# Two rows of maxima per head group issued from ScalarE's DMA queue instead of SyncE's

## What was changed

SyncE no longer loads the rows of maxima. ScalarE issues the same two DMAs per unit on its own queue: the first pair ahead of its first copy of the convolution, and the pair of unit m+1 in turn 15 of unit m, behind what it does at the end of turn 14 (`after_turn`) and ahead of the exponentials of turn 15. The waits on the semaphores and the tiles are the same.

```diff
--- before.py
+++ after.py
@@ -593,13 +593,6 @@
                         sp.wait_ge(s_xd, 16 * (j - 1))
                         sp.dma_start(xhl[:, :, :, :], xn_d[j - 2]).then_inc(s_xin, 16)
 
-                    def max_rows(m):
-                        g = m % HG
-                        for r, src in ((96, mhi), (97, mlo)):
-                            sp.wait_ge(s_ms, 2 * m + r - 95)
-                            sp.dma_start(qs[r:r + 1, g, :, :].rearrange("o h n -> o (h n)"),
-                                         src[:, g, :]).then_inc(s_mrow[g], 16)
-
                     def store_out(m, c):
                         i, g = divmod(m, HG)
                         sp.wait_ge(s_yo, m * CH + c + 1)
@@ -623,7 +616,6 @@
                         stack_rows(sp, m)
                     store_parts(2)
                     store_parts(3)
-                    max_rows(0)
                     for n in range(CONV_AHEAD):
                         load_toe(n + TR)
                     for m in range(NM):
@@ -637,8 +629,6 @@
                                 store_out(m - 1, 1)
                             if k == 10 and m + HG < NM:
                                 store_qk(sp, m + HG)
-                            if k == 14 and m + 1 < NM:
-                                max_rows(m + 1)
                             if k == 15 and m + 1 < NM:
                                 store_out(m, 0)
                             if k == 9 and m == NM - 3:
@@ -841,12 +831,22 @@
                             qk_high(1, w // 2)
 
                     act.wait_ge(s_xd, 32)
+                    def max_rows(m):
+                        g = m % HG
+                        for r, src in ((96, mhi), (97, mlo)):
+                            act.wait_ge(s_ms, 2 * m + r - 95)
+                            act.dma_start(qs[r:r + 1, g, :, :].rearrange("o h n -> o (h n)"),
+                                         src[:, g, :]).then_inc(s_mrow[g], 16)
+
+                    max_rows(0)
                     for n in range(CONV_AHEAD):
                         conv_evac(n)
                     for m in range(NM):
                         for k in range(TURNS):
                             if m or k:
                                 after_turn(*divmod(m * TURNS + k - 1, TURNS))
+                            if k == 15 and m + 1 < NM:
+                                max_rows(m + 1)
                             if m * STEPS + k >= RP:
                                 weights_free(m * STEPS + k)
                             for h in range(HQ):
```

## The program it belongs to

```python
def _L0_conv_ref(x, ...):
    qkv = _bn(_conv(x, qkv_w), ...)          # 1x1 convolution, batch norm
    # split in 4 areas of 1024 pixels, 8 heads of 32 channels
    attn = jnp.einsum('bhdn,bhdm->bhnm', q, k) * scale
    attn = jax.nn.softmax(attn, axis=-1)
    out = jnp.einsum('bhdm,bhnm->bhdn', v, attn)
    pe = _bn(_conv(v_img, pe_w, pad=3, groups=C), ...)   # 7x7, depthwise
    return _bn(_conv(out + pe, proj_w), ...)

x = x + _L0_conv_ref(_gn(x), ...)            # layer 0
x = x + _L1_conv_ref(_gn(x), ...)            # layer 1: deformable 3x3 convolution
```

## Where the time went without the edit

| | us |
|---|---|
| median of 3 runs | 930.07 |
| lowest and highest | 921.46, 941.65 |
| the profiled execution's time | 923.33 |
| its span on the slowest core (904.8 to 921.5 over the cores) | 921.5 |
| TensorE matmuls busy | 747.4 (81%) |
| VectorE busy | 621.8 (67%) |
| GpSimd busy | 612.3 (66%) |
| ScalarE busy | 500.4 (54%) |

### One profiled run, no edit

How to read it: one execution, slowest core, us unless ns; L and a number is a source line. 1 busy time by engine, 2 the same in 40 slices (tenths; PEclk the granted TensorE clock), 3 DMA queues, 4 the chain that set the end, 5 groups by cost and what they waited for, 6 DMA issues and landing times. The chain is left out here.

```text
span 921.5 us, 15235 instructions; the slowest of 8 cores (904.8 to 921.5 us)
## 1 busy us (share of the span) xinstructions
PE 747.4 (81%) x5772; PEld 319.0 (35%) x5772; DVE 621.8 (67%) x955; ACT 500.4 (54%) x912; POOL 612.3 (66%) x275
## 2 busy tenths in 40 slices
PE   1597999999999999999997989691277666768766
PEld 0264333333343333433332323250133333324333
DVE  6599777777777776877663386812476676667865
ACT  1352677777787777777676665130243333334432
POOL 1570689999999999999999364100765585556750
PEclk8699899999999999999999899886598898879989
DMA  7347467968767787797987594089999899899992
GB/s 234 112 140 204 143 192 177 256 219 217 231 192 217 226 219 209 208 224 237 239 260 212 168 261 147 13 211 249 316 344 315 279 272 304 252 312 319 315 321 81
DMA packets 66672, 208.44 MB, mean 226 GB/s; under 512 B 8092, under 2 KB 25756, under 8 KB 56360
## 3 DMA queue, kind: packets, MB, share of 16 engines
q1 hardware_dynamic: 45864, 131.97, 50.1%
q0 software_dynamic: 20736, 75.51, 25.4%
HBM read 177.54 MB, written 29.78 MB: 225 GB/s over the span
## 5 line engine op out<-in xcount | busy, mean ns | idle before, releaser
L882 DVE TENSOR_REDUCE nmx<-ring 128x2 f32<-128x1024 f32 x256 | 301.1, 1217 | 108.0 <-PE ring L1141 107.9
L855 ACT ACTIVATE probs<-ring 128x512 f32<-128x512 f32 x512 | 315.2, 709 | 64.5 <-PE ring L1163 59.8
L1534 POOL DMA_INDIRECT arena<-gather_table,idc x144 | 157.3, 1092 | 141.4 <-DVE sm L1620 61.3
L694 POOL TENSOR_TENSOR psum<-probs 128x2048 f32<-128x2048 f32 x42 | 216.0, 5144 | 49.9 <-ACT probs L855 49.9
L1654 PE MATMUL pac<-smt,wds 128*128 128x512 f32 x288 | 148.9, 665 | 36.6 <-ACT smt L1549 33.1
L694 POOL TENSOR_TENSOR psum<-psum,probs 128x2048 f32<-128x2048 f32 x28 | 155.2, 5544 | 5.1 <-POOL psum L694 4.1
L1163 PE MATMUL ring<-q_stack,k_stack 98*128 98x512 f16 x512 | 137.2, 389 | 2.0 <-DVE nmx L882 1.9
L1549 ACT COPY smt<-ptr 128x512 f32<-128x512 f32 x72 | 41.9, 583 | 148.1 <-PE ptr L1666 77.6
L1606 DVE SCALAR_TENSOR_TENSOR arena<-arena,wtc 128x256 f32<-128x256 f32 x144 | 63.9, 480 | 84.8 <-ACT arena L1559 52.4
L1177 PE MATMUL acc<-probs,v_odd_pairs 128*32 128x512 f32 x896 | 119.8, 607 | 0.2 <-ACT yo L804 0.2
L1666 PE MATMUL ptr<-cst,sm 128*128 128x128 f32 x288 | 46.2, 288 | 67.1 <-DVE sm L1620 55.9
(11 more groups left out here) (193 smaller groups left out, 616.0 us busy)
## 6 DMA issues: line engine op xcount, KB each, us to landing
toep<-toe SPq DMA_DIRECT2D x61, 1024.0 KB, 7.0
gather_table<-probs SPq DMA_DIRECT2D x16, 512.0 KB, 8.7
q_stack<-queries_keys SPq DMA_DIRECT2D x24, 256.0 KB, 9.1
k_stack<-queries_keys SPq DMA_DIRECT2D x24, 256.0 KB, 11.1
probs<-xr SPq DMA_DIRECT2D x4, 1024.0 KB, 13.0
queries_keys<-qk_high SPq DMA_DIRECT2D x8, 512.0 KB, 7.9
queries_keys<-qk_low SPq DMA_DIRECT2D x8, 512.0 KB, 8.9
conv_of_values<-conv_out SPq DMA_DIRECT2D x16, 256.0 KB, 7.6
```

Of the source, the lines that this page charges most:

```text
L694: gp.tensor_tensor(total, part[0] if x == 1 else total, part[x], ALU.add).then_inc(s_add, 1)
L855: act.activation(pr[:, (m * STEPS + k) % RP, h, :], ring[:, S_BANK[m, n] % RING_BANKS, :], ACT.Exp, scale=1.0 / WS ** 2).then_inc(s_e, 1)
L882: dve.tensor_reduce(nmx[:, g, :, c].rearrange("p (h t) -> p h t", t=NT)[:, h:h + 2, t], ring[:, b:b + 2, :], AX.X, ALU.max, negate=True).t ...
L1534: gp.indirect_dma_start(gat[:, r, :, :].rearrange("p q c -> p (q c)"), None, tab, bass.IndirectOffsetOnAxis(ap=idc[:, e, u:u + 1], axis=0) ...
```

## On the chip

New time over old: 1.0354, so slower.

With the rows of maxima on ScalarE's queue in turn 15 the kernel takes 962.19 us (median of 10 runs) against 931.49 us before, 30.7 us more. The ratio is 1.0354, with a 95% interval of 1.0302 to 1.0406. The range of the prediction, 924 to 951 us, doesn't hold it.

The account below looks back on a forecast made before the run. The prediction took TensorE to bound the attention stage and added 1 us of waiting at each of seven handovers, 7 us on 930, for 937 us; range 924 to 951 us in 8 of 10 cases.

Parts of the forecast that it names:

- TensorE bounds the stage: Attention stage: TensorE busy 57.69 of 58.00 us in one group's stretch, so a wait ahead of it counts nearly in full.
- the landing time of before, 3.9 us in the median: At seven handovers: issued later, mlo lands at 271.8 us, 1.2 us too late for the scores; about 1 us each.
- a queue of their own might let the rows pass the 1 MB load and save time: Handovers: rows no longer stand behind the 1 MB convolution loads, slow landings vanish, kernel near 924 us.
- The 12.3 us landing: Longest issue-to-landing time of the rows before; where one held TensorE for some 6 us, its vanishing would give near 924 us.
- ScalarE's 1.1 us of issuing would be mostly hidden: Turn 15: exponentials start 1.1 us later, mostly hidden, as ScalarE is busy only 44.97 of 58 us.
- the banks which ScalarE frees aren't the next ones wanted: Turn 15: reason given, beside ScalarE's spare time, why most of the exponentials' 1.1 us delay stays hidden.
- The other case that was named: Seven handovers: ScalarE's queue lands as slowly as the 12.3 us landings, waits of 3 to 4 us, about 955 us.

## Afterwards

### Why the prediction was wrong

The main cause of the measured loss: in turn 15 the two rows of maxima (8 KB each) are issued right behind a 1 MB load of the convolution's matrices, released by the same event, and the second lands only when that load has drained, 7.7 us after its issue in place of 4.3 (means over six handovers of eight cores). TensorE, which bounds the stage, then stands idle for 4.0 us at each of six handovers. Two runs isolate it. With SyncE issuing the rows in turn 15 behind that load, and nothing on ScalarE, the kernel took 956.77 us; with SyncE issuing them at the same point but ahead of that load it took 931.97 us, with no wait. The kernel before took 928.52 and 929.11 us beside them.

- **That TensorE bounds the stage, and that a wait before the first scores counts nearly in full: right.** At each of the six handovers, on every core, the wait ended 0.1 us after the second row had landed, and the unit grew from 58.55 to 64.96 us.
- **That the landing time of before, 3.9 us in the median, would hold at the new place: wrong, and the step that failed.** The prediction carried the landing over as a property of the load, to be added to a later issue, and got a wait of about 1 us. But the landing belongs to what stands ahead of it. In turn 14, at the handover that the prediction used, the rows were issued 1.3 us behind a 1 MB load, with the next one 2.9 us after them; in turn 15 they came 0.01 us behind that next load, and the first of their packets moved 5.2 us after the issue, where it took 1.1 us with SyncE issuing them ahead of the load. The 0.34 us issue of that load on SyncE, at 267.08 us in the timeline of before, stood 0.28 us ahead of the predicted issue of the rows, at 267.36, and was not looked at (these loads are shown below the list).
- **That a queue of their own might let the rows pass the 1 MB load and save time (the strongest way to the other side): wrong where it counted.** Behind the load they landed no sooner on ScalarE's queue (7.8 us in the median over four cores) than on SyncE's (6.4 us), and ahead of it as fast on either (4.4 and 4.6 us in turn 14). The Trainium skill, on the page "DMA: Bandwidth & Descriptors" under "Issuing engines are not separate DMA queues", says that DMAs of all issuing engines run on the same 16 DMA engines; in keeping with it, ScalarE's rows were held up by a load on SyncE's queue, with their first packet 5.2 us after the issue. The Trainium skill, on the same page under "Queues, rings and completion order", says that each DMA engine takes turns packet by packet between the queues that have work for it; by that, rows queued early would have moved among the packets of the load, but at the handover measured all but two of the load's 128 packets had started before the first of theirs. The measurement decides for this case. At the seventh handover alone a queue of their own did bring the rows past such a load: with ScalarE issuing them in turn 14 the second row landed 0.8 to 3.3 us ahead of it on all cores, where on SyncE's queue it landed 0.3 to 1.0 us after it. The 12.3 us landing that the prediction hoped to shorten was there, but it had not held TensorE, which in the kernel before, on the slowest core, waited 7.5 us for the load itself.
- **That ScalarE's 1.1 us of issuing would be mostly hidden: partly wrong.** Turn 15 grew by 0.9 us: TensorE waited for the exponentials in all six handovers, 4.6 us in total on the slowest core. With the loads on ScalarE and no wait for the rows left (issued in turn 14, or the 1 MB load held back) a unit still took 0.6 to 1.1 us more than before; in turn 14 ScalarE also waited 1.2 us for the first row to be made. The prediction's reason, that the banks which ScalarE frees aren't the next ones wanted, doesn't hold: the approximate scores of the same turn go into the two banks that the turn's first two exponentials free, and at the handover into the fourth unit, on the slowest core, they started only behind those two, after 0.74 us of waiting.
- **What was left out: the clock.** After an idle stretch of 3.91 us the next turn's 49 matmuls took 5.02 us at a mean granted clock of 0.68, where they take 3.60 at 1.00. On the mean that is 1.6 us a handover. In three of the 48 handovers, after idle stretches of 2.8 to 3.4 us, the turn stayed at 3.60 us.
- **The size.** Forecast: 1 us at seven handovers, 7 us. Measured: 4.0 of idle time, 0.9 by ScalarE and 1.6 by the clock, 6.5 us at each of six, less 3.8 us by which the seventh unit was shorter, for a cause not shown; the stage grew by 32.3 us and the kernel by 30.7. The other case that was named, a queue as slow as the slowest landings and 955 us, was near in time, but its reason was another: the load ahead, not the queue.

The loads around the rows in the kernel before, as SyncE issued them (start us, us):

```profile
262.89 0.33 SPq L582 DMA_DIRECT2D toep<-toe  x1
...
264.17 0.52 SPq L600 DMA_DIRECT2D q_stack<-mhi  x1
...
264.73 0.58 SPq L600 DMA_DIRECT2D q_stack<-mlo  x1
...
267.08 0.34 SPq L582 DMA_DIRECT2D toep<-toe  x1
267.09 0.27 ACT L821 COPY conv_out<-misc 128x128 f32<-128x128 f32 x1
```

Left open: why the rows on a queue of their own pass the load at the seventh handover and not at the first six, and whether it is decided ahead of the DMA engines or in them (not tried); why, behind the load, the second row landed 1.5 us after it on ScalarE's queue and 0.6 us after it on SyncE's (means over six handovers of eight cores); and some 5 us that the loads on ScalarE in turn 14 cost, which the attention stage doesn't show.

### What to carry to other kernels

Price a small load that an engine waits for by the transfers issued in the few microseconds ahead of it, on other queues too; before moving one, look in the timeline for the large load that the same event releases, and keep the small one ahead. Here the same two rows at the same point cost 28 us behind a 1 MB load and 3 us, no more than the scatter, ahead of it. A DMA issued by a computing engine also takes that engine's time, here over 1 us for two, and where the data isn't made yet the engine waits for it first, here 1.2 to 1.5 us with the loads in turn 14.

### What the runs showed of the hardware

An 8 KB load on ScalarE's queue, which carried nothing else, landed as late as the 1 MB load that SyncE had issued 0.01 us ahead of it: 6.6 us after the issue for both, with its first packet at 5.2 us. Without such a load ahead the first packet came after 1.1 to 1.2 us, on either queue. Issued 2.5 us behind a 1 MB load that took 11 to 15 us to land, the second of two such loads landed 0.8 to 3.3 us ahead of it from ScalarE's queue and 0.3 to 1.0 us behind it from SyncE's. One idle stretch of 3.9 us cost 1.4 us more in the turn behind it, by the clock granted afterwards (0.68 in place of 1.00).
